# Neighbour sums from two float32r parts instead of three bf16 parts

### What is the reference?

```python
# three graph layers
for l in range(3):
    neigh = segment_sum(h[src], dst, num_segments=n) * inv_deg
    h = h @ Ws_self[l] + neigh @ Ws_neigh[l] + bs[l]
    if l != 2:
        h = relu(h)
...
# the convolution
agg = segment_sum(xn[edge_index[0]], edge_index[1], num_segments=N) / maximum(deg, 1.0)[:, None]
conv_out = relu(agg @ W_conv + b_conv)
```

### Which lines change?

Each z tile is cut into two float32r parts instead of three bf16 parts: ScalarE copies PSUM to a float32r tensor, which rounds, and VectorE writes the difference as float32r. The counts are no longer split; ScalarE copies them, five source tiles at a time, from float32 into a ring of float32r buffers (three in the graph layers, four in the convolution), and the sum of a tile is 10 x 2 = 20 float32r matmuls. The flag now asks for counts above 256: VectorE scans five tiles of `adj`, ScalarE the other five, and nothing is written back to `adj`. The flag's other branch uses plain float32. GpSimd's part of z is gone. Node sums have a ring of two buffers where they had three. In the edge stage the layer norm and the first products start two and three steps earlier, and those left over are issued before the last window loop, the last four after it. The turn of the degrees is issued after the first neighbour sum.

```diff
-        FIRST_LN, FIRST_Z = 6, 13
+        FIRST_LN, FIRST_Z = 4, 10
...
-        def pool_z_lo(e, l, i, parts, diff):
-            e.wait_ge(z_mid, l * NT + i + 1)
-            e.tensor_tensor(parts[2][:, i, :], diff[:, i % 2, :], parts[1][:, i, :], ALU.subtract).then_inc(z_lo, 1)
...
-            e.copy(parts[0][:, i, :], psum[0:TP, b, :]).then_inc(z_hi, 1)
+            e.copy(z_hi_rows[i], psum[0:TP, b, :]).then_inc(z_hi, 1)
+
+        def act_counts(e, l, i):
+
+            for h in range(2):
+                n = 2 * i + h
+                before_it = n - (3 if l < N_GNN else 4)
+                if before_it >= 0:
+                    e.wait_ge(neigh_mm if before_it % 2 else half_mm, l * NT + before_it // 2 + 1)
+                elif n == 0 and l > 0:
+                    e.wait_ge(neigh_mm, l * NT)
+                e.copy(counts_at(l, n), adj[:, h * HALF_T:(h + 1) * HALF_T, tile(i)]).then_inc(counts_in, 1)
...
+            for n in range(HALF_T):
+                e.wait_ge(lo_squared, 3 * STATIC_RUNS + n)
+                e.activation(above[0], adj[:, HALF_T + n, 0:N_TOK], ACT.Relu, bias=minus_exact[0:TP],
+                             accum_out=lo_sum[:, HALF_T + n:HALF_T + n + 1]).then_inc(lo_squared, 1)
...
-            e.tensor_tensor(diff[:, i % 2, :], psum[0:TP, b, :], parts[0][:, i, :], ALU.subtract).then_inc(z_diff, 1)
-            e.wait_ge(z_diff, n + 1)
-            e.tensor_copy(parts[1][:, i, :], diff[:, i % 2, :]).then_inc(z_mid, 1)
+        def vec_z(e, l, i, b, lo_rows):
+            e.wait_ge(z_hi, l * NT + i + 1)
+            e.tensor_tensor(lo_rows[i], psum[0:TP, b, :], z_hi_rows[i].bitcast(F32), ALU.subtract).then_inc(z_lo, 1)
...
-            for s in range(NT):
-                e.scalar_tensor_tensor(adj_lo[:, s, :], adj[:, s, :], 1.0, adj_hi[:, s, :], ALU.mult, ALU.subtract,
-                                       accum_out=lo_sum[:, s:s + 1]).then_inc(v_own, v.up())
...
+            for n in range(HALF_T):
+                e.wait_ge(v_own, v.n)
+                e.tensor_scalar(above[1], adj[:, n, 0:N_TOK], EXACT, None, ALU.is_gt, ALU.add,
+                                accum_out=lo_sum[:, n:n + 1]).then_inc(v_own, v.up())
+            for i in range(NT - 2, NT):
+                vec_z(e, 0, i, z_bank(0, i), z_lo_rows)
...
             with e.Else():
-                group(e, psum[0:TP, b, :], [(adj_hi[:, s, tile(i)], z[:, s, :]) for s in range(NT)
-                                            for z in parts]).then_inc(neigh_mm, 1)
+                for n, (s, z) in enumerate(pairs):
+                    if n % NT == 0:
+                        e.wait_ge(counts_in, 2 * (l * NT + i) + n // NT + 1)
+                    ins = e.matmul(psum[0:TP, b, :], counts_at(l, 2 * i + n // NT)[:, s % HALF_T, :], z[s],
+                                   start=(n == 0), stop=(n == len(pairs) - 1))
+                    if n == NT - 1:
+                        ins.then_inc(half_mm, 1)
+                ins.then_inc(neigh_mm, 1)
...
+            for n in range(STATIC_RUNS - FIRST_Z, 8 * NT - KD):
+                pe_first_product(e, n)
             e.wait_ge(edge_vec, KEY + 1)
...
-            for t in range(STATIC_RUNS, STEPS):
-                pe_first_product(e, t - FIRST_Z)
```

More of the change, by code:

```diff
@@ L6 @@
 F32 = mybir.dt.float32
+F32R = mybir.dt.float32r
 BF16 = mybir.dt.bfloat16
@@ L29 @@
 FAR = 4096.0
+EXACT = 256.0
 TILE_MUL, TILE_SHIFT = 8389, 20
@@ L79, in sem, with sb_twice @@
             return ctx.enter_context(nc.semaphore(name))
+        def sb_twice(name, shape):
+            with nc.sbuf_tensor("sb_" + name, shape, F32) as plain:
+                first = plain[:]
+            return first, sb(name + "_r", shape, F32R)
         x_res = sb("x_res", [TP, NT, D])
@@ L87, in build @@
         adj = a_reg[0:TP].rearrange("p (s n) -> p s n", s=NT)
-        adj_halves = a_reg[0:TP].bitcast(BF16).rearrange("p (s n h) -> p s n h", s=NT, h=2)
-        adj_lo, adj_hi = adj_halves[:, :, :, 0], adj_halves[:, :, :, 1]
-        htok = sb("htok", [TP, NT, D])
+        adj_hi = a_reg[0:TP].bitcast(BF16).rearrange("p (s n h) -> p s n h", s=NT, h=2)[:, :, :, 1]
+        htok, htok_r = sb_twice("htok", [TP, NT, D])
         htok_flat = htok.rearrange("p t n -> p (t n)")
-        hT_conv = sb("hT_conv", [128, KD * N_TOK + KD * D])
+        hT_conv, hT_conv_r = sb_twice("hT_conv", [128, KD * N_TOK + KD * D])
         hT = hT_conv[:, 0:KD * N_TOK].rearrange("p (k n) -> p k n", k=KD)
         w_conv = hT_conv[:, KD * N_TOK:].rearrange("p (k n) -> p k n", k=KD)
[L96 to L99, removed]
+        z_reg, z_reg_r = sb_twice("z_reg", [128, NT * D])
+        w_reg, w_reg_r = sb_twice("w_reg", [128, 2, 6 * 1024])
         w_conv_flat = w_conv.rearrange("p k n -> p (k n)")
@@ L107, in build @@
         eps = sb("eps", [128, 1])
-        zeros = sb("zeros", [1, 512], BF16)
+        zeros = sb("zeros", [1, 2], BF16)
+        minus_exact = sb("minus_exact", [128, 1])
+        z_last = sb("z_last", [TP, D], F32R)
         lo_sum = sb("lo_sum", [TP, NT + 1])
@@ L132, in build @@
         one16 = sb("one16", [128, N_EXP])
-        sil = sb("sil", [128, 2, 418])
+        sil, sil_r = sb_twice("sil", [128, 2, 418])
         n1 = sb("n1", [128, 2, KD])
@@ L167, in build @@
         TAIL = D - KD * TP
-        self_tail = w_conv_flat[0:TP, 1760:1760 + NT * TAIL].rearrange("p (t n) -> p t n", t=NT)
+        self_tail = w_conv_flat[0:TP, 1928:1928 + NT * TAIL].rearrange("p (t n) -> p t n", t=NT)
         deg_row = blk[0:1, 1536:1536 + N_TOK]
+        above = [v[0:TP].bitcast(BF16)[:, 0:N_TOK] for v in (w_conv_flat[:, 0:625], blk[:, 2800:3425])]
         w_flat = w_reg.rearrange("p s n -> p (s n)")
@@ L175, in build @@
         self_sum = blk[0:TP, 1536:2560].rearrange("p (l d) -> p l d", d=D)
-        gnn_parts = z_hi_mid + [htok_flat[:, 5 * D:].bitcast(BF16).rearrange("p (t n) -> p t n", n=D)]
-        gnn_diff = htok[:, 3:5, :]
-        normed = w_conv_flat[0:TP].rearrange("p (r n) -> p r n", r=4)
+        node_row = blk[0:TP, 2560:3584].rearrange("p (r d) -> p r d", d=D)
+        normed = w_reg[0:TP, 1, 0:4 * D].rearrange("p (r n) -> p r n", r=4)
+        HALF_T = NT // 2
+        z_hi_rows = [z_reg_r[0:TP, i * D:(i + 1) * D] for i in range(NT)]
+        z_lo_rows = [htok_r[:, i, :] for i in range(NT)]
+        count_ring = [hT_conv_r[0:TP, KD * N_TOK + n * HALF_T * TP:KD * N_TOK + (n + 1) * HALF_T * TP] for n in range(3)]
         rt = blk[0:TP, 16:16 + 2400]
@@ L261, in build @@
         qfT = w_reg[:, 1, 1040:1552].rearrange("p (m n) -> p m n", m=2)
-        conv_sum = w_reg[0:TP, 1, 1552:2576].rearrange("p (r d) -> p r d", r=2)
-        conv_parts = z_hi_mid + [
-            w_reg[0:TP, 1, 2576:2576 + NT * D // 2].bitcast(BF16).rearrange("p (t n) -> p t n", n=D)]
+        conv_lo_rows = [w_reg_r[0:TP, 1, 1552 + i * D:1552 + (i + 1) * D] for i in range(NT - 2)] + [
+            sil_r.rearrange("p h n -> p (h n)")[0:TP, 0:D], z_last]
+        conv_ring = [hT_conv_r[0:TP, n * HALF_T * TP:(n + 1) * HALF_T * TP] for n in range(4)]
         v_ext = w_reg[:, 1, 0:1040].rearrange("p (t h d) -> p t h d", t=2, h=HEADS)
@@ L333, in build @@
             sem(n) for n in ("lo_squared", "lo_ready", "hot_ready", "adj_mm", "adj_added"))
-        split_done, flag_mm, flag_ready = (sem(n) for n in ("split_done", "flag_mm", "flag_ready"))
+        adj_whole, above_seen, flag_mm, flag_ready = (
+            sem(n) for n in ("adj_whole", "above_seen", "flag_mm", "flag_ready"))
         deg_mm, deg_in, deg_turned, self_in, bias_added = (
@@ L339, in build @@
         turned, hT_in = sem("turned"), sem("hT_in")
-        z_mm, z_hi, z_diff, z_mid, z_lo = (sem(n) for n in ("z_mm", "z_hi", "z_diff", "z_mid", "z_lo"))
+        z_mm, z_hi, z_lo = (sem(n) for n in ("z_mm", "z_hi", "z_lo"))
+        counts_in, half_mm = (sem(n) for n in ("counts_in", "half_mm"))
         self_mm, neigh_mm, self_added, node_sum, x_gnn = (
@@ L373, in build @@
             sem(n) for n in ("at_turned", "attnT_in", "ha_mm", "ha_in", "shifted"))
-        conv_summed, conv_added, y_ready, mean_mm, centered, squared, var_mm, var_std, scaled_vec, scaled_pool, x_two = (
-            sem(n) for n in ("conv_summed", "conv_added", "y_ready", "mean_mm", "centered", "squared", "var_mm",
+        conv_added, y_ready, mean_mm, centered, squared, var_mm, var_std, scaled_vec, scaled_pool, x_two = (
+            sem(n) for n in ("conv_added", "y_ready", "mean_mm", "centered", "squared", "var_mm",
                              "var_std", "scaled_vec", "scaled_pool", "x_two"))
@@ L440, in self_view, with counts_at @@
             return hT[0:TP, :, tile(i)]
-        FIRST_LN, FIRST_Z = 6, 13
+        def counts_at(l, n):
+            at = (count_ring if l < N_GNN else conv_ring)
+            return at[n % len(at)].rearrange("p (s n) -> p s n", s=HALF_T)
+        FIRST_LN, FIRST_Z = 4, 10
         def of_tiles(t, s, first=0, last=NT):
@@ L618, in gpsimd @@
```

(98 more changed lines are left out.)

67 lines of the change are left out of this document (33 added, 34 removed).

### What did one profiled run look like?

How to read it: one execution, slowest core, us unless ns; L and a number is a source line. 1 busy time by engine, 2 the same in 40 slices (tenths; PEclk the granted TensorE clock), 3 DMA queues, 4 the chain that set the end, 5 groups by cost and what they waited for, 6 DMA issues and landing times.

```text
span 1602.3 us, 19251 instructions
## 1 busy us (share of the span) xinstructions
PE 1385.2 (86%) x6464; PEld 843.1 (53%) x6465; DVE 626.9 (39%) x1624; ACT 401.2 (25%) x908; POOL 210.9 (13%) x235
## 2 busy tenths in 40 slices
PE   5798799999999999889798998888299999577587
PEld 3444366455455455367565766555164665243365
DVE  9999722211233342111111111111563333538892
ACT  5888101100100110011111111111132110228363
POOL 1000100200200017101111011111722300200000
PEclk8999999999999999989999999999589899879799
DMA  9000000000020103341235115505540000200001
GB/s 233 18 1 1 1 1 2 1 1 1 0 81 25 67 13 80 113 168 39 84 139 199 43 36 201 195 31 186 136 135 0 1 1 2 85 1 0 1 27 39
DMA packets 45329, 95.73 MB, mean 60 GB/s; under 512 B 8551, under 2 KB 11681, under 8 KB 44089
## 3 DMA queue, kind: packets, MB, share of 16 engines
q1 hardware_dynamic: 27205, 68.70, 12.8%
q0 software_dynamic: 10592, 16.10, 3.7%
q10 hardware_dynamic: 7444, 9.78, 1.7%
HBM read 79.58 MB, written 14.92 MB: 59 GB/s over the span
## 4 chain that ended last, share of the span: by engine, by line
PE 69%; DVE 17%; issue 4%; ACT 4%; DMA 3%; ACTq 1%; DVEq 1%; POOL 0%; POOLq 0%
PE psum L393 52%; PE psum L1707 6%; DVE sb_hT_conv L1283 3%; DVE sb_a_reg L1291 2%; DMA slot_outs<-sb_blk 2%; PE psum L1732 2%; PE psum L1764 1%; PE psum L421 1%; PE psum L1719 1%; DVE sb_a_reg L1348 1%; DVE sb_stats L401 1%; PE psum L1682 1%; DMA sb_z_reg<-slot_outs,sb_slot_i 1%; DVEq L1287 1%; ACTq L730 1%
## 5 line engine op out<-in xcount | busy, mean ns | idle before, releaser
L393 PE MATMUL psum<-sb_z_reg,sb_a_reg 125*125 125x512 bf16 x800 | 241.1, 383 | 0.2 <-issue 0.2
L393 PE MATMUL psum<-sb_w_reg,sb_blk 128*128 128x256 f32 x832 | 195.7, 390 | 6.6 <-issue 6.6
L393 PEld LDWEIGHTS psum<-sb_w_reg,sb_blk 128*128 128x128 f32 x832 | 160.6, 196 | 37.7 <-issue 16.9
L393 PE MATMUL psum<-sb_w_reg,sb_hT_conv 128*125 128x512 f32 (+1 forms) x376 | 167.7, 595 | 7.3 <-ACT sb_hT_conv L941 7.3
L393 PEld LDWEIGHTS psum<-sb_z_reg,sb_a_reg 125*125 125x125 bf16 x800 | 110.3, 139 | 72.1 <-issue 16.3
L393 PE MATMUL psum<-sb_htok,sb_a_reg 125*125 125x512 bf16 x300 | 114.2, 381 | 0.0
L393 PEld LDWEIGHTS psum<-sb_w_reg,sb_hT_conv 128*125 128x125 f32 (+1 forms) x376 | 68.3, 188 | 85.0 <-issue 75.4
L393 PE MATMUL psum<-sb_hT_conv,sb_w_reg 128*128 128x416 f32 (+2 forms) x304 | 102.6, 498 | 8.4 <-ACT sb_hT_conv L427 8.4
L1082 DVE TENSOR_TENSOR sb_blk<-sb_blk,psum 128x256 f32<-128x256 f32 x52 | 21.9, 422 | 215.4 <-ACT sb_blk L713 215.4
L1707 PE MATMUL psum<-sb_w_reg,sb_blk 128*128 128x512 f32 x208 | 100.4, 605 | 2.1
L1821 PE MATMUL psum<-sb_hT_conv,sb_sil 125*125 125x400 bf16 x316 | 76.3, 368 | 27.5 <-issue 11.1
(11 more groups left out here) (359 smaller groups left out, 1741.9 us busy)
## 6 DMA issues: line engine op xcount, KB each, us to landing
sb_hT_conv<-w_expert SPq DMA_DIRECT2D x7, 2048.0 KB, 11.1
sb_w_reg<-w_expert SPq DMA_DIRECT2D x6, 2048.0 KB, 10.0
sb_hT_conv<-w_expert SPq DMA_DIRECT2D x7, 1024.0 KB, 13.1
slot_outs<-sb_blk ACTq DMA_DIRECT2D x26, 256.0 KB
sb_w_reg<-w_expert SPq DMA_DIRECT2D x6, 1024.0 KB, 12.6
sb_w_reg<-w_gnn SPq DMA_DIRECT2D x1, 4096.0 KB, 42.4
sb_w_reg<-w_qkv SPq DMA_DIRECT2D x1, 3072.0 KB, 19.7
rows<-sb_hT_conv SPq DMA_DIRECT2D x10, 250.0 KB
```

The source lines that it names most:

```text
L393: ins = e.matmul(out, l, r, start=(n == 0), stop=(n == len(pairs) - 1))
```

### How long did it take before?

| what | value |
|---|---|
| median of 3 executions | 1613.17 us |
| profiled execution: its time, its span | 1604.1 us, 1602.3 us |
| mean granted TensorE clock | 0.941 of 2.4 GHz |
| busy over the span: TensorE, VectorE, ScalarE, GpSimd | 86%, 39%, 25%, 13% |
| busy in 0 to 185 us: TensorE, VectorE, ScalarE, GpSimd | 142.24, 177.54, 129.28, 16.92 us |
| busy in 320 to 400 us: TensorE, VectorE, ScalarE, GpSimd | 80.00, 10.79, 4.13, 0.00 us |
| chain that ended last, by engine | TensorE 69%, VectorE 17%, ScalarE 4%, DMA 3% |
| bf16 neighbour-sum matmuls found in the trace | 1100 records, 355.3 us busy |

### Faster or slower?

The kernel now needs 6.2% less time.

The changed kernel took 1509.59 us (median of 4, 1503.47 to 1512.22), against 1607.62 us for the kernel before on the same chip (median of 4, 1600.91 to 1614.72). The ratio is 0.9384, with a 95% interval of 0.9324 to 0.9445: 98 us faster.

The account below looks back on a forecast made before the run. TensorE alone was taken to pace the neighbour sums, and VectorE the edge stage. Gains of 73 to 89 + 11 + 7 - 2, so 89 to 105 us off 1613 us, gave 1514 us, range 1490 to 1545 us.

Parts of the forecast that it names:

- The sums: Neighbour sums on TensorE: 20 matmuls instead of 30, each sum 4.4 to 4.8 us; 40 sums give back 73 to 89 us.
- The price of a float32r matmul: Neighbour sums: one product of plain float32's four suffices for rounded operands, so about 0.22 to 0.24 us a matmul.
- The weight load as the limit: Neighbour sums on TensorE: the float32 weight load of 0.19 us just fits under the matmul's 0.22 to 0.24 us.
- The edge stage: Stage bound by VectorE: eight casts of 0.43 us and the one-hot group's slowdown beside GpSimd go, saving 11 us.
- The split: Ten VectorE operations of about 1.65 us become five, ScalarE doing the rest beside; saves 7 us after two z differences.
- The leftover products: Products issued ahead of the window loop may give 2 us back.
- The convolution, taken at the same gain a sum: Convolution sums counted among the 40, each going from 6.62 us to 4.4 to 4.8 us.
- The strongest way to slower: Neighbour sums: float32r at 0.435 us a matmul, sums 83 us more, kernel about 1680 us; slower by over 1%: chance 0.09.

### Why was the prediction right?

The forecast was 1514 us, within 1490 to 1545 us, and faster by over 1%; the kernel took 1509.59 us. By its terms:

- **The sums, forecast at 73 to 89 us.** This was the main term, and it is the main cause: each of the 40 neighbour sums (counts of edges times z, the features multiplied with the neighbour weights) has 20 matmuls where it had 30, and TensorE alone sets the pace there. A sum in the graph layers fell from 6.47 to 4.64 us, 40 x 1.83 = 73 us. The number of matmuls is what counts: the kernel before with the third bf16 part left out of the sums, and nothing else, took 1520.78 us against 1607.81 us. Those 87 us, less the 13 us that float32r costs more than bf16 (40 x 0.32), plus the 25 us of the edge stage and the scans, are 99 us; measured were 98. That 73 us is the very low end has a small cause of its own: the forecast took 20 matmuls, 4.4 to 4.8 us, off the 6.62 us that a sum takes between attention heads. In the graph layers, where 30 of the 40 sums are, 30 matmuls took 6.47 us; the 0.15 us too much, counted 40 times, are 6 us.
- **The price of a float32r matmul, forecast at 0.22 to 0.24 us.** It measured 0.232 us. No row had it. The forecast came from plain float32 taking two records of 0.435 us, four times bf16, as if each operand were worked in two halves, with rounded operands needing one product of the four. The price fits that picture; no run looks inside the product. The Trainium skill ("FP8 and Floating Point Precision", section "TensorE Precision Notes") tells the same of plain float32, four passes of high and low parts. By that rule one pass is, as an estimate, 0.87 / 4 = 0.22 us, and the trace is 7% above it.
- **The weight load as the limit.** The forecast saw the load of 0.19 us "just fit" under the matmul. That step was wrong, though it did not move the number: when the float32r sums were cut to 256 columns, the matmuls followed each other every 0.119 us while each load still took 0.18 to 0.19 us. The duration of a load's record is thus not the least time between two loads, and it gave the forecast no bound.
- **The edge stage, forecast at 11 us, measured 11.5 us.** This is the first stage, which turns the edge list into counts. The forecast put its gain down to two things on VectorE, a cast for each of eight z tiles and a slow group of one-hot operations beside each GpSimd operation. The groups give 8 x 0.96 = 7.7 us and the casts 8 x 0.43 = 3.4 us, 11.1 of the 11.5 us. The first is shown: with a GpSimd operation put back on each z tile, and nobody waiting for it, the group went from 1.01 to 2.03 us after six of the eight tiles, and VectorE lost 7.2 us over the eight. The casts were not put back, so their share is argued from their duration. The Trainium skill ("SBUF — State Buffer", section "SBUF: two separate sides") says that VectorE, in a two-port mode or with two inputs in SBUF, and GpSimd take a shared port pair in turn: whoever starts first holds it for the whole instruction, and the other blocks. The trace agrees: the group's later results came only behind the end of GpSimd's operation (1.38 us long), and twice it was GpSimd's operation that took longer, 2.08 us. Which mode VectorE ran in no run shows.
- **The split, forecast at 7 us: mis-sized.** The split was ten VectorE operations that cut the counts into bf16 halves; now five operations on VectorE and five on ScalarE only look for counts above 256. The stretch from the first of them to the first sum shrank from 24.5 to 10.7 us, by 13.9 us. On VectorE the scans and z differences gave 8.9 us of that (17.5 to 8.6 us), of which TensorE's last products took 0.3 us back. With all ten scans on VectorE the stretch was 18.0 us, so sharing them is worth 7.3 us. The step that the forecast left out is the turn of the degrees, which brings the row of node degrees into a column: before, ScalarE's three copies and 20 small TensorE records held the first sum up for 5.3 us (196.09 to 201.4 us). Behind the first sum it costs 2.3 us, a net gain of 3.0 us by the two traces, and 2.2 us when it was moved back alone.
- **The leftover products, forecast to cost 2 us.** These are the products z of the first layer that do not fit into the edge loop. Ahead of the window loop they cost 0.2 us. The last four come behind it, and with them TensorE ends 0.4 us after VectorE's scans and differences: it, and no longer VectorE, now ends that stretch.
- **The convolution, taken at the same gain a sum.** It gave 21.0 us where 10 x 1.83 is 18.3. The rest goes with the granted clock: before, two turns of the attention heads ran at a mean granted clock of 0.78 and 0.77 and took 15.55 and 14.90 us, where their like at a clock of 1.00 took 12.22 and 11.61; after, one ran at 0.74 and took 12.94 us, where its like took 9.83. That is 6.6 us lost before and 3.1 us after, 3.5 us apart. The traces do not say why one execution had two such turns and the other had one.
- **The strongest way to slower, float32r at half the bf16 rate, 1680 us.** It did not come: 0.232 us, not 0.435.

The terms as measured, 73 + 2.7 + 11.5 + 13.9 - 0.2 = 100.9 us, match the 100.6 us between the profiled executions. In the first layer the turn's 2.3 us are offset mostly by the 1.8 us that the first two sums lost before, at a mean granted clock of 0.77 in the first of them. So some 5 us of the 100.6 are clock, and the medians, 98 us apart, are the better measure.

The mechanism was right in the main, and the total was nearer than its terms, which is luck. The middle of the forecast gain was 97 us, and 98 us came. The sums came 8 us under their middle, and the stretch of the split 7 us over, mostly by a step that was not in the forecast. The forecast also started from 1613 us where the kernel before has a median of 1607.6 us over four executions; 97 us off that would be 1511 us.

### What carries over to other kernels?

Where TensorE paces a stage and streams 512 columns a matmul, count the matmuls first: going from three bf16 parts to two float32r parts is worth a third of them, and costs 7% back on each. A sum of two bf16 parts was faster still (4.32 against 4.64 us), so ask first what accuracy the sum needs. A weight load's duration in the trace did not tell how often loads can start; look at the spacing of narrower matmuls before taking it as a limit. Look also at what stands between stages: here the scans and a small transpose chain on the path, with a GpSimd pass that nobody waited for but that slowed VectorE, were a quarter of the gain.

### What did the runs show of the hardware that was not expected?

- Float32r matmuls streamed at 0.45 to 0.46 ns a column (0.233, 0.203, 0.175 and 0.119 us for 512, 448, 384 and 256 columns), where bf16 took 0.216 us for 512 columns, 0.42 ns a column, all at a granted clock of 1.00.
- Float32 weight loads of 0.18 to 0.19 us each started every 0.12 us, one behind the other.
- A VectorE group of four operations and a GpSimd operation that overlapped did not both go on: after six z tiles VectorE's group took 2.03 instead of 1.01 us and GpSimd's operation 1.38 to 1.44 us, after two the group took 1.01 us and GpSimd's operation 2.08 us.
- Executions of one kernel spread with the mean granted clock: the four of the changed kernel took 1503.47, 1507.47, 1511.71 and 1512.22 us at 0.944, 0.941, 0.937 and 0.933.
